# Sliding-window attention with a ternary feed-forward: PV four steps behind the scores, ternary transposes behind output tile 2, threshold sums one step sooner

## What was changed

`LAG` goes from 3 to 4, so that a head's tile t is multiplied with its values at step t + 4, and tiles 4 to 7 in the first four steps of the next phase. The copy of an output's first half moves to step 0 of the next phase on ScalarE, and GpSimd's split of it with it; GpSimd prepares the next head's weights ahead of the split of the second half. The four groups of ternary transposes, of which two stood in steps 6 and 7 of the last phase and two behind output tile 3, all stand behind output tile 2, with their copies out of PSUM. The partition sums for the ternary thresholds come at the end of the phase before the last one in place of step 0 of the last.

```diff
--- before.py
+++ after.py
@@ -291,7 +291,7 @@
 
             return 16 * (p * 2 + a)
 
-        LAG = 3
+        LAG = 4
 
         def var(t):
             return 0 if t == 0 else 2 if t == ST - 1 else 1
@@ -475,12 +475,13 @@
                 nc.gpsimd.tensor_tensor(o[:, 1, :], of[:, quad, lo:512], o[:, 0, :], ALU.subtract).then_inc(s_olo, 1)
 
             def phase(p, a, work):
+                if a == 1:
+                    globalnorm(p)
+                if not (p is 0 and a == 0):
+                    outputs(p - 1 + a, 1 - a, 0)
+                work()
                 if not (p is 0 and a == 0):
                     outputs(p - 1 + a, 1 - a, 1)
-                work()
-                if a == 0:
-                    globalnorm(p)
-                outputs(p, a, 0)
 
             firstvalues()
             split(1, 1, None)
@@ -498,11 +499,13 @@
                 pair(p)
             nc.gpsimd.memset(halfs[:, :], 0.5).then_inc(s_mask, 1)
             phase(LAST - 1, 0, lambda: nexthead(NH - 2, 0, blk(LAST - 1, 0, 0)))
+            globalnorm(LAST - 1)
             rowscales(NH - 1, 1)
 
             pool.wait_ge(s_womx, NPAIR)
             pool.wait_ge(s_inv, 5 * NH)
             nc.gpsimd.tensor_tensor(woz[:, :], wom[:, :], invv[:, :], ALU.mult).then_inc(s_womx, 1)
+            outputs(LAST - 1, 0, 0)
             split(NH - 1, 1, blk(LAST - 1, 1, 0))
             outputs(LAST - 1, 0, 1)
             pool.wait_ge(s_womx, NPAIR + 4)
@@ -612,8 +615,8 @@
                                              accum_out=grs[:, :]).then_inc(s_ge, 1)
                     if s + 2 < ST or follows:
                         exp(*((p, a, s + 2) if s + 2 < ST else (p + a, 1 - a, s + 2 - ST)))
-                    if s == 4 + LAG and follows:
-                        outcopy(p, a, 0)
+                    if s == 0 and not (p is 0 and a == 0):
+                        outcopy(p - 1 + a, 1 - a, 0)
                     if s == LAG and not (p is 0 and a == 0):
                         outcopy(p - 1 + a, 1 - a, 1)
             def ternarycopy(i):
@@ -666,12 +669,10 @@
             phase(LAST, 1, LASTB, False)
 
 
-            ternarycopy(0)
             lasthigh(0)
-            ternarycopy(1)
             lasthigh(1)
-            ternarycopy(2)
-            ternarycopy(3)
+            for i in range(4):
+                ternarycopy(i)
             nc.scalar.activation(rs[:, 0:1], b1c[:, 0:1], ACT.Gelu).then_inc(s_warm, 1)
             xthi(4, 0, 0)
             xthi(5, 1, 0)
@@ -951,9 +952,9 @@
                         wolargest(p * 2)
                     if s % 2 == 1 and ((p is LAST - 1 and a == 1) or (p is LAST and a == 0)):
                         magnitude(1 - a, s // 2)
+                    if p is LAST and a == 0 and s == 7:
+                        thresholds(0)
                     if not follows:
-                        if s == 0:
-                            thresholds(0)
                         for n in ((), (), (), (0,), (1,), (2, 3), (4,), (5, 6, 7))[s]:
                             ternary(n)
 
@@ -1335,8 +1336,6 @@
                     if not follows:
                         for t, heads in AHEAD[s]:
                             output(t, heads)
-                        if s >= 6:
-                            ternary_transposes(s - 6)
 
             def lay(h):
 
@@ -1391,6 +1390,7 @@
             phase(LAST - 1, 1, BESIDE[1], True)
             phase(LAST, 0, BESIDE[0], True)
             phase(LAST, 1, LASTB, False)
+            attend(LAST, 1, 4)
             attend(LAST, 1, 5)
             output(0, (12, 13))
             output(1, (12, 13))
@@ -1399,9 +1399,9 @@
             output(0, (14, 15))
             output(1, (14, 15))
             output(2, range(NH))
+            for i in range(4):
+                ternary_transposes(i)
             output(3, range(NH))
-            ternary_transposes(2)
-            ternary_transposes(3)
             output(4, range(NH))
             transpose_xn(4, 0, 0, ST + 4)
             transpose_xn(5, 1, 0, ST + 4)
```

## The program it belongs to

```python
local = jnp.abs(q_pos - kv_pos) < 32
glob = (q_pos < 16) | (kv_pos < 16)
scores = einsum('bhqd,bhkd->bhqk', q, k) * SCALING + mask
out = einsum('bhqk,bhkd->bhqd', softmax(scores), v)
x = x + out @ Wo                      # q, k, v from _layernorm(x)

scale = jnp.maximum(jnp.mean(jnp.abs(w)), 1e-8)
w_ternary = jnp.clip(jnp.round(w / scale), -1.0, 1.0)
h = gelu(_layernorm(x) @ w1q.T + b1, approximate=False)
x = x + h @ w2q.T + b2
```

## Baseline

| | |
|---|---|
| median of 3 runs | 396.9 us (396.35 to 402.36) |
| profiled execution | 394.96 us, span 393.0 us, mean granted TensorE clock 0.974 |
| PE (matmul) busy | 341.1 us, 87% |
| DVE busy | 284.8 us, 72% |
| ACT busy | 228.2 us, 58% |
| POOL busy | 184.3 us, 47% |
| chain that ended last | PE 53%, DMA 10%, DVE 10%, issue 8%, SPq 5%, ACT 5% |

### Profiler output for the unedited kernel

How to read it: one execution, slowest core, us unless ns; L and a number is a source line. 1 busy time by engine, 2 the same in 40 slices (tenths; PEclk the granted TensorE clock), 3 DMA queues, 4 the chain that set the end, 5 groups by cost and what they waited for, 6 DMA issues and landing times.

```text
span 393.0 us, 12295 instructions
## 1 busy us (share of the span) xinstructions
PE 341.1 (87%) x4309; PEld 257.6 (66%) x4309; DVE 284.8 (72%) x920; ACT 228.2 (58%) x605; POOL 184.3 (47%) x211
## 2 busy tenths in 40 slices
PE   0677989898998999899899988979988599999976
PEld 0354758667775867667586775748567488875745
DVE  5968767786787778678777878695876981546681
ACT  1246866675777768477777867584775230425170
POOL 4242346284465728536472853764988900300300
PEclk9999989999999999899999999898999979999999
DMA  8703565545455454445545454654545110000002
GB/s 243 212 7 78 103 119 63 118 64 125 88 117 121 79 120 78 111 86 112 128 75 118 84 120 99 168 129 108 114 79 90 28 28 2 0 2 0 29 0 82
DMA packets 95536, 34.66 MB, mean 88 GB/s; under 512 B 74896, under 2 KB 95504, under 8 KB 95504
## 3 DMA queue, kind: packets, MB, share of 16 engines
q1 hardware_dynamic: 94688, 33.84, 40.7%
q10 hardware_dynamic: 816, 0.39, 0.4%
HBM read 11.67 MB, written 1.05 MB: 32 GB/s over the span
## 4 chain that ended last, share of the span: by engine, by line
PE 53%; DMA 10%; DVE 10%; issue 8%; SPq 5%; ACT 5%; POOL 0%; DVEq 0%; ACTq 0%; POOLq 0%
PE pj L1150 11%; PE oo L1189 9%; PE pj L1157 7%; DMA pt<-ph 5%; DMA vext<-v 5%; PE pj L1283 5%; PE tp L1174 4%; SPq L336 3%; PE ss L1174 3%; PE tp L1283 3%; PE pj L1196 3%; PE oo L1434 2%; DVE ph L807 2%; PE pj L1210 2%; DVE ot L1086 1%
## 5 line engine op out<-in xcount | busy, mean ns | idle before, releaser
L1150 PE MATMUL pj<-xT,wsp 128*128 128x512 f16 x384 | 97.7, 392 | 2.4 <-DVE xT L758 1.5
L1189 PE MATMUL oo<-pt,v 128*128 128x128 f16 (+1 forms) x384 | 42.7, 220 | 22.8 <-issue 10.7
L1150 PEld LDWEIGHTS pj<-xT,wsp 128*128 128x128 f16 x384 | 35.4, 100 | 35.9 <-issue 3.9
L472 POOL CAST ot<-of 128x512 f32 (+3 forms) x30 | 18.4, 615 | 78.1 <-ACT of L588 78.1
L1157 PE MATMUL pj<-wsp,xT 128*128 128x128 f16 x768 | 49.4, 222 | 0.0
L794 DVE CUSTOM_DVE_ANT_0 tp<-tp,mask,sc 128x208 f32<-128x208 f32 x64 | 28.1, 439 | 24.7 <-PE tp L1174 23.8
L1157 PEld LDWEIGHTS pj<-wsp,xT 128*128 128x128 f16 x768 | 45.6, 99 | 0.2
L1189 PE MATMUL oo<-pt,vext 80*128 80x128 f16 (+1 forms) x384 | 43.3, 222 | 0.0
L1189 PEld LDWEIGHTS oo<-pt,v 128*128 128x128 f16 x384 | 23.1, 97 | 24.5 <-issue 22.8
L572 ACT ACTIVATE tp<-tp,mn 128x208 f32<-128x208 f32 x64 | 26.1, 408 | 21.6 <-DVE mn L794 21.1
L475 POOL TENSOR_TENSOR ot<-of,ot 128x512 f32 (+3 forms) x30 | 34.2, 1141 | 7.5 <-POOL ot L472 7.5
(11 more groups left out here) (173 smaller groups left out, 751.7 us busy)
## 6 DMA issues: line engine op xcount, KB each, us to landing
vext<-v SPq DMA_DIRECT2D x32, 112.0 KB, 2.3
wo_st<-in_L_attn_Wo_dram SPq DMA_DIRECT2D x1, 2048.0 KB, 11.4
wst<-in_L_attn_Wk_dram SPq DMA_DIRECT2D x15, 128.0 KB, 2.3
wst<-in_L_attn_Wq_dram SPq DMA_DIRECT2D x15, 128.0 KB, 2.3
wst<-in_L_attn_Wv_dram SPq DMA_DIRECT2D x15, 128.0 KB, 2.4
x_sb<-_attn_hidden_states_dram SPq DMA_DIRECT2D x2, 512.0 KB, 5.3
vext<-v SPq DMA_DIRECT2D x32, 32.0 KB, 2.2
pt<-ph SPq DMA_TRANSPOSE x64, 3.1
```

The costliest lines, as they stand in the source:

```text
L472: nc.gpsimd.tensor_copy(o[:, 0, :], of[:, quad, lo:512]).then_inc(s_ohi, 1)
L1150: last = mm(bk[bank], wsp[:, a, lw, m, c, :], xT[:, c, lx, i * 512:(i + 1) * 512], start=n == 0, stop=n == len(passes) - 1)
L1189: last = mm(dst, w, m, start=i == 0, stop=i == 5)
```

## A guess before measuring

The prediction took TensorE to set the pace in the attention phases, stopping ahead of PV products. 396.9 - 18 (stops) - 4 (clock) + 4 (returning waits) gave about 379 us, put down as 379.5, range 373 to 389.

## Measured

The kernel now needs 6.5% less time.

The changed kernel takes 371.12 us (median of 4 runs, 369.96 to 372.02) against 396.8 us before. The ratio is 0.9355, with a 95% interval of 0.9315 to 0.9394. The profiled execution took 370.46 us with a span of 368.6 us.

A forecast was written before the change was run, and what follows sets the result against it.

The forecast's parts named there:

- waits that would return: Attention phases: once phases shrink by over a us, some waits for freed banks or evacuations return, VectorE limiting next; 4 us back.
- the lower clock: Attention phases: a TensorE stop also costs time at a lower clock, 1.2 us after one stop; 4 us of this saved.
- the value copies land last: At step 3 of each phase: the value copies, queued behind a transpose, land last ahead of the PV products.
- Stops removed: Ahead of each head's first PV product: with four steps of lag, about 18 of 20.1 us of TensorE stops vanish.
- The tail: Last phase and after: little gained from moved ternary transposes, about 1 us from the sooner threshold; counted as zero.
- the 4.5 us wait for the ternary weights: Last phase: TensorE's 4.5 us wait at the first ternary transpose goes, but little of it is gained.
- the idling that the forecast described: Last phase: TensorE idles instead for the last two tiles' probabilities, begun behind ternary work, and a 3 us transpose.
- the transposes now delay output tile 3: Last phase: the moved ternary transposes stand ahead of output tile 3 and its normalisation; no separate size given.

## Looking back

### Why the prediction named the right cause and missed the time

The measured time, 371.12 us, lies below the forecast of 379.5 us and below its range of 373 to 389 us. The direction and the mechanism were right. Two terms of the sum were wrong by about as much: 4 us given back for waits that would return, where 0.4 us came, and 4 us for the lower clock, where 7.5 us were won. Together they are about 7 of the 8.4 us missed.

**The main cause.** The change is 25.7 us faster because TensorE hardly stops any more ahead of the first PV product of each head: 16 stops with 20.1 us before, 3 with 2.1 us after. The stop came from two DMA copies of shifted values, issued behind a transpose on the SyncE queue that waited for VectorE; they held TensorE up for 0.5 to 2.6 us after step 3 wanted them. A lag of four steps wants them a step later. Taking only the lag back gave 399.87 us, 0.65% above the kernel before. Keeping the lag of four but awaiting these copies at step 3 gave a ratio of 0.9908 in place of 0.9355, nearly all the loss; awaiting the first transposed tiles there gave 370.36 us, no loss. With lag three and the copies issued ahead of the transpose the kernel took 374.95 us. The forecast said that the value copies land last, and that was right.

The Trainium skill, "DMA: Bandwidth & Descriptors", section "Anatomy of one DMA — SWDGE (gpsimd) path", says that a semaphore wait happens on the issuing sequencer before dispatch. The trace agrees: the start of the copies moved when the waiting instruction ahead of them was moved behind. For DMAs issued from GpSimd the same section puts the fixed part at about 2.0 us, most of it the confirmation that the data has landed. The copies here were issued from SyncE and took 2.2 to 2.3 us from issue to landing; how that time divides no run here shows.

**Stops removed: right in size.** The forecast took away 18 of the 20.1 us of stops ahead of the first PV products, and these fell from 20.1 to 2.1 us. From the first scores to the threshold sums all of PE's idle time fell by 18.6 us, 0.9 us of it a wait for the threshold sums.

**The clock: right in kind, too small.** The forecast allowed 4 us for time at the lower clock, from one phase in which six matmuls took 2.64 in place of 1.46 us. PE's busy time in the attention phases fell by 7.5 us, with the granted clock going from 0.97 to 1.00. Such stretches followed only 4 of 18 stops, but each spanned more than those six matmuls and cost 1.7 us, by an estimate from the granted clock, where the forecast read 1.2 us: at 55.9 us the slow stretch went on into the scores, where nine matmuls took 0.75 in place of 0.48 us. That the stops cause them was shown by filling the stops, at a lag of three, with matmuls whose results nobody reads: the clock was 1.00 in the phases and the time 391.63 us against 399.87 us.

The Trainium skill, "TensorE: Matmul & The Clock Gate", in Part 1, section "What's actually happening", says that the clock is at one of two levels, 1.2 or 2.4 GHz, by how busy TensorE has been. Its section "HAM oscillation — how this bites in real kernels" describes a kernel that falls back to the lower level during its DMA waits. The runs agree with both, with 1.46 and 2.64 us for the same six matmuls and with the lower level gone when the waits were filled.

**Waits that would return: wrong, the one step whose mechanism failed.** The forecast gave 4 us back because VectorE was busy 13.19 of 16 us and would become the limit, though it noted that VectorE still waited for TensorE. It did not become the limit: PE's new waits in the phases were 0.4 us, and PE was busy 98% of them. VectorE's 24.7 us idle ahead of one of its two groups of masking was already there because PE was late; it shrank to 5.5 us. Over the phases VectorE's idle time fell from 61.3 to 36.9 us, which absorbed the shorter phases. Its busy share rose from 77% to 85% there and the pace stayed with PE. A high busy share was taken for a coming wait, when the idle time on the same rows was room.

**The tail: counted as zero.** It became 1.85 us longer behind the threshold transpose, with 0.9 us gained just before it. As forecast, taking away the 4.5 us wait for the ternary weights bought nothing, and TensorE idled there still: for 4.4 us the trace names GpSimd's last output weights, which the forecast had not listed. That wait hardly set the pace, as the chain that ended last goes through VectorE's ternary work there, and the last transposed tiles came 3 us after the output weights. With lag three the wait for the output weights was 0.6 us, and TensorE stood 5.4 us for those tiles instead, which is the idling that the forecast described. As forecast too, the transposes now delay output tile 3 and the normalisation behind it: with them put back the tail was 1.3 us shorter in the trace (96.3 against 97.65 us). The times of 369.15 and 371.12 us lean the same way, but the intervals of their ratios overlap, so this gain is not settled.

In sum: 18 + 4 - 4 = 18 us were forecast (396.9 - 18 is 378.9 us, put down as 379.5); the traces show 26.15 us in the attention phases, less 1.85 us in the tail and 0.1 us elsewhere gained, which is the 24.4 us between the spans of 393.0 and 368.6 us.

### What to carry to other kernels

When an engine stops once per phase for a DMA, look at what stands ahead of that DMA in its queue before lengthening the pipeline: moving two copies ahead of the waiting transpose gave 6.1 of 7.1 points here, without a longer lag. Price a stop of TensorE with the time at the lower clock that follows some of them, taken over the whole stage from the busy time of the same work, not from one example. Do not charge a speed-up for the next-busiest engine without asking how much of its idle time is waiting for the engine that is sped up.

### What the hardware showed that was not expected

Stops of equal length had unequal consequences: two of 1.94 us were followed by 1.89 us and by 1.46 us for the same six matmuls. The kernels with many such stops also scattered more: 392.21 to 401.57 us in 11 runs with the value copies awaited a step early and 396.86 to 402.58 us in 10 with lag three, against 369.96 to 372.02 us in 4 runs of the changed kernel and 391.06 to 391.85 us in 4 with the stops filled. And the kernel with lag three gained 8.2 us by doing 320 useless matmuls in time in which TensorE would otherwise have stood idle.
